# A vision tower: query weights folded into the keys, value weights applied behind the attention, a gated product kept in PSUM, a layer norm step on VectorE, a new order of steps

**Trace summary.** The page is one execution under the profiler, slowest core; times in us unless marked ns, Lnnn a source line. Parts: engine busy times, 40 slices in busy tenths (PEclk is TensorE's granted clock), DMA queues, the critical chain, the costliest instruction groups (busy, mean ns, idle before and its releaser), DMA issues.

```text
span 4990.0 us, 133115 instructions
## 1 busy us (share of the span) xinstructions
PE 4810.1 (96%) x46464; PEld 3290.4 (66%) x46464; DVE 4333.3 (87%) x9213; ACT 3681.1 (74%) x7425; POOL 2795.9 (56%) x4068
## 2 busy tenths in 40 slices
PE   1899999999999999999999999999999999999998
PEld 1566666666666666666666666666666666666665
DVE  5689889888888889889889889889888898888886
ACT  1677777777777777777777777777777777777774
POOL 1455555655655555555555555555555555555554
PEclk8899999999999999999999999999999999999999
DMA  2112112112112112111111111121121121121111
GB/s 89 36 44 65 54 45 66 52 47 66 50 49 66 50 50 63 51 51 57 54 53 56 51 59 56 50 59 56 50 59 56 48 61 56 46 64 55 44 46 48
DMA packets 240408, 272.07 MB, mean 55 GB/s; under 512 B 33153, under 2 KB 232584, under 8 KB 239496
## 3 DMA queue, kind: packets, MB, share of 16 engines
q1 hardware_dynamic: 239752, 263.57, 18.0%
HBM read 241.56 MB, written 21.27 MB: 53 GB/s over the span
## 4 chain that ended last, share of the span: by engine, by line
PE 89%; DVE 6%; issue 4%; DMA 1%; ACT 0%; SPq 0%; POOLq 0%; POOL 0%; DVEq 0%; ACTq 0%
PE bank_g L1179 15%; PE bank_u L1179 14%; PE ring L1179 7%; PE ring L1305 6%; PE ring L1263 5%; PE ring L1289 4%; PE bank_d L1453 3%; PE bank_d L1457 3%; PE bank_d L1456 3%; PE bank_d L1455 3%; PE bank_d L1454 3%; PE ring L1214 3%; PE ring L1192 2%; PE ring L1194 2%; PE ring L1193 2%
## 5 line engine op out<-in xcount | busy, mean ns | idle before, releaser
L639 POOL TENSOR_TENSOR hid<-ga,hid 128x394 f16<-128x394 f32 (+1 forms) x896 | 849.5, 948 | 667.0 <-ACT hid L846 553.2
L974 DVE TENSOR_REDUCE mx<-ring 100x4 f16<-100x788 f32 x768 | 751.1, 978 | 217.7 <-PE ring L1263 206.9
L1151 DVE SCALAR_TENSOR_TENSOR ga<-th,ga 128x394 f32<-128x394 f32 (+1 forms) x896 | 842.7, 940 | 30.7
L719 ACT ACTIVATE probs<-ring 100x800 f32<-100x800 f32 x768 | 620.6, 834 | 182.3 <-PE ring L1289 177.8
L1179 PE MATMUL bank_g<-xp,w_high 128*128 128x394 f16 x2688 | 745.1, 331 | 9.6 <-DVE ga L1128 8.6
L1179 PE MATMUL bank_u<-xp,w_high 128*128 128x394 f16 x2688 | 744.1, 331 | 0.8 <-DVE ga L1147 0.8
L830 ACT ACTIVATE th<-bank_g,half_gbias 128x394 f32<-128x394 f32 (+1 forms) x896 | 527.7, 589 | 237.8 <-PE bank_g L1179 228.4
L1179 PE MATMUL bank_g<-xp,w_low 128*128 128x394 f16 x1792 | 591.4, 330 | 0.0
L1179 PE MATMUL bank_u<-xp,w_low 128*128 128x394 f16 x1792 | 591.2, 330 | 0.0
L1147 DVE SCALAR_TENSOR_TENSOR ga<-bank_u,ubias,ga 128x394 f32<-128x394 f32 (+1 forms) x896 | 552.9, 617 | 39.7 <-PE bank_u L1179 28.6
L1128 DVE SCALAR_TENSOR_TENSOR ga<-bank_g,gbias,cs 128x394 f32<-128x394 f32 x768 | 474.0, 617 | 39.6 <-ACT th L830 26.1
(11 more groups left out here) (225 smaller groups left out, 13156.1 us busy)
## 6 DMA issues: line engine op xcount, KB each, us to landing
xin<-in_x SPq DMA_DIRECT2D x128, 600.0 KB, 4.6
cs<-gates_turned SPq DMA_DIRECT2D x512, 147.8 KB, 3.0
cs<-gates_turned SPq DMA_DIRECT2D x512, 98.5 KB, 3.1
cs<-gates_turned SPq DMA_DIRECT2D x512, 49.2 KB, 2.7
out<-res SPq DMA_DIRECT2D x64, 300.0 KB
qs<-mxt SPq DMA_DIRECT2D x256, 2.3 KB
probs<-in_w_split SPq DMA_DIRECT2D x1, 1728.0 KB, 8.8
gates_turned<-ct SPq DMA_DIRECT2D x64, 24.6 KB, 1.5
```

The costliest lines, as they stand in the source:

```text
L639: nc.gpsimd.tensor_tensor(hid[0:n, u % HID_SLOTS, 1, 0:FT], ub[u % 2][0:n, 0:FT], hid[0:n, u % HID_SLOTS, 0, 0:FT], ALU.subtract).then_inc ...
L719: nc.scalar.activation(probs[0:TR, 2 * j:2 * j + 2, :, :].rearrange("p h t n -> p h (t n)"), ring_both(("S2", a, j))[0:TR, :, 0:2 * TC], A ...
L974: nc.vector.tensor_reduce(mx[a][:, :, 2 * j:2 * j + 2].rearrange("p t y -> p y t"), ring_both(("S1", a, j))[0:TR, :, 0:2 * TC].rearrange(" ...
L1151: nc.vector.scalar_tensor_tensor(out=ub[u % 2][0:n, 0:FT], in0=th[u % 2][0:n, 0:FT], scalar=1.0, in1=ub[u % 2][0:n, 0:FT], op0=ALU.add, op ...
```

**Timings so far.**

| | before |
|---|---|
| time, median of 3 | 4995.67 us (4991.75 to 4995.75) |
| the profiled execution's own time, and its span | 4991.83 us, 4990.0 us |
| TensorE (PE) busy | 4810.1 us, 96% |
| TensorE weight load (PEld) busy | 3290.4 us, 66% |
| VectorE (DVE) busy | 4333.3 us, 87% |
| ScalarE (ACT) busy | 3681.1 us, 74% |
| GpSimd (POOL) busy | 2795.9 us, 56% |
| granted TensorE clock, mean | 0.992 of full speed |

**Reference program.**

```python
# images: 128, SEQ = 197 tokens, 12 heads of 16 columns
tokens = patches @ W_map.T + b_map            # class token and positions added
x = (tokens - mean) / sqrt(var + eps) * ln_w + ln_b
xh = x.reshape(n, SEQ, 12, 16)
q = einsum('bshd,hed->bshe', xh, Wq) + bq     # 16x16 weights for each head
k = einsum('bshd,hed->bshe', xh, Wk) + bk
v = einsum('bshd,hed->bshe', xh, Wv) + bv
att = softmax(einsum('bshd,bthd->bhst', q, k) / sqrt(16))
h = tokens + einsum('bhst,bthd->bshd', att, v).reshape(n, SEQ, 192)
h = h + linear_attention(layernorm(h))        # gelu(q) @ gelu(k.T @ v), projected
h = h + experts(layernorm(h))                 # 16 routed (4 taken) + 2 shared experts
# experts: (silu(x @ Wg + bg) * (x @ Wu + bu)) @ Wd, weighted and summed
```

**Patch.** Scores are `q.k`, with `q = Wq x + bq` and `k = Wk x + bk`. The change computes once, at the start, a matrix for each pair of heads from Wq, Wk and both biases (`folded`), multiplies the tokens' turned high and low parts by it to give the key side, and uses the turned tokens themselves as the query side. The stage Q is gone from TensorE, ScalarE and VectorE. The attention then sums the normalised tokens instead of the values, so that the stage V is gone from TensorE and ScalarE; the value weights and a column that carries the sum of the exponentials (`wv`, `VALUE` = 17 columns for each head) are applied where the heads were turned by an identity. The second step of the layer norms in front of the linear attention and of the experts goes from ScalarE (with two small steps on GpSimd) to VectorE. The up product of the experts, with bias and gate, is written back into `bank_u` instead of SBUF and read from there, and TensorE's next up product waits for the reader. The order of the steps is a new one. At the start, 44 small DMAs take the place of 25, the many small copies that built the query and key weights go, and six matmuls are added.

```diff
-PE_STAGES = dict(EM=1, MEAN=1, VAR=1, XT=2, Q=3, K=3, V=1, S1=6, MT=1, S2=6, PV=3, OT=2,
+PE_STAGES = dict(EM=1, MEAN=1, VAR=1, XT=2, K=3, S1=6, MT=1, S2=6, PV=3, OT=2,
...
-            def queries(i, a, k):
-
-                dve.wait_ge(sem["q_high"][a], nth("q_high", i, k))
-                tiles = qs[a][:, 2 * k:2 * k + 2, :]
-                nc.vector.scalar_tensor_tensor(out=tiles, in0=tiles, scalar=low_rows[:, 0:1], in1=two_tiles(("Q", a, k)),
-                                               op0=ALU.mult, op1=ALU.add).then_inc(sem["q_made"][a], 1)
...
+            def standardise(i, a, src, name):
+
+                dve.wait_ge(sem[name + "_rstd"][a], nth(name + "_rstd", i, RSQRT_STEPS - 1))
+                if used(i, a):
+                    dve.wait_ge(sem[name + "_low"][1 - a], nth(name + "_low", i - 1 + a, 1))
+                for t in range(2):
+                    nc.vector.tensor_scalar(xn[name][a][:, t, :], src[a][:, t, :], bna[name][a][:, t, 0:1], rs2[name][a][:, t:t + 1],
+                                            ALU.subtract, ALU.mult).then_inc(sem[name][a], 1)
...
-                nc.vector.scalar_tensor_tensor(out=ub[u % 2][0:n, 0:FT], in0=bank_u[0:n, 0:FT],
+                nc.vector.scalar_tensor_tensor(out=bank_u[0:n, 0:FT], in0=bank_u[0:n, 0:FT],
                                                scalar=ubias[0:n, m:m + 1], in1=ga[u % 2][0:n, 0:FT],
                                                op0=ALU.add, op1=ALU.mult).then_inc(pair_sem["upped"], 1)
...
                 nc.vector.scalar_tensor_tensor(out=ub[u % 2][0:n, 0:FT], in0=th[u % 2][0:n, 0:FT], scalar=1.0,
-                                               in1=ub[u % 2][0:n, 0:FT], op0=ALU.add, op1=ALU.mult
+                                               in1=bank_u[0:n, 0:FT], op0=ALU.add, op1=ALU.mult
                                                ).then_inc(pair_sem["hidden"], 1)
...
-            def project(stage, m):
...
-            def project_v(i, a, k):
...
+            def project(i, a, k):
...
+                    last = mm(ring_bank(step)[:, y * TC:(y + 1) * TC], wk[:, j, :], qs[a][:, j, :], start=True, stop=True)
+                last.then_inc(sem["K"][a], 1)
...
                 for g in range(3):
-                    last = nc.tensor.transpose(ring_bank(step)[0:TR, 128 * g:128 * g + 128],
-                                               ots[a][:, g, t * TR:(t + 1) * TR], ident32)
+                    last = mm(ring_bank(step)[0:TR, 4 * VALUE * g:4 * VALUE * (g + 1)], ots[a][:, g, t * TR:(t + 1) * TR],
+                              wv[:, g, :, :].rearrange("p y e -> p (y e)"), start=True, stop=True)
...
             def ffn_value(j, u, k):
                 if u >= 1:
-                    pe.wait_ge(pair_sem["upped"], nth("upped", j, u - 1))
+                    pe.wait_ge(pair_sem["hidden"], nth("hidden", j, u - 1))
```

More of the change, by code:

```diff
@@ L74 @@
             tanh=14, gated=14, upped=14, hidden=14, hidden_high=14, hidden_low=14, down=2, stored=1)
-READ_BY = dict(EM="tokens", MEAN="neg_mean", VAR="variance", XT="x_turned", Q="q_made", K="k_made",
-               V="v_made", S1="row_max", MT="max_turned", S2="probs", PV="heads_out", OT="heads",
+READ_BY = dict(EM="tokens", MEAN="neg_mean", VAR="variance", XT="x_turned", K="k_made",
+               S1="row_max", MT="max_turned", S2="probs", PV="heads_out", OT="heads",
                XT2="x2_turned", KV="kv", LQ="gelu_q", KVT="gelu_kv", GW="kv_proj", Y="h2",
@@ L98 @@
 ORDER_OF_STEPS = """
[L99 to L109, removed]
+    b.LN3A a.OT/0 a.OT/1 a.XT3 U/13 SPLIT/12 a.EM b.S2/0 HL b.XT3 a.LN2S a.EM_END b.S2/1 RT ROUTE/0 G/0
+    a.MEAN DN/10 b.S2/2 a.LN2A b.S2/3 U/0 DN/11 ROUTE/1 a.VAR DN/12 SPLIT/13 b.S2/4 b.S2/5 G/1 a.N1
+    ROUTE/2 ROUTE/3 a.XT2 b.PV/0 b.PV/1 b.PV/2 U/1 a.KV/0 a.XT b.OT/0 SPLIT/0 a.XT/1 CT b.OT/1 G/2
+    a.KV/1 CB/0 a.K/0 CB/1 a.K/1 SPLIT/1 b.LN2S DN/13 CB/2 a.K/2 CB/3 a.LQ U/2 b.LN2A b.EM DN/0 G/3
+    a.S1/0 b.EM_END a.KVT U/3 SPLIT/2 b.XT2 G/4 CB/4 SPLIT/3 a.S1/1 b.MEAN b.DT U/4 a.S1/2 a.KVM b.KV/0
+    G/5 a.S1/3 SPLIT/4 b.VAR DN/1 U/5 a.XS a.GW b.KV/1 G/6 CB/5 SPLIT/5 a.S1/4 a.DT b.LQ CB/6 U/6 CB/7
+    b.N1 a.S1/5 b.KVT G/7 a.Y b.XT a.MT U/7 CB/8 b.KVM b.XT/1 a.LN3S b.K/0 DN/2 SPLIT/6 G/8 b.K/1 b.K/2
+    b.GW DN/3 SPLIT/7 CB/9 U/8 DN/4 b.S1/0 a.S2/0 DN/5 G/9 b.Y U/9 SPLIT/8 b.S1/1 DN/6 CB/10 G/10 a.S2/1
+    b.S1/2 DN/7 U/10 b.S1/3 SPLIT/9 a.S2/2 G/11 a.S2/3 SPLIT/10 b.S1/4 DN/8 U/11 a.S2/4 b.LN3S a.S2/5
+    b.XS DN/9 G/12 b.S1/5 a.LN3A CB/11 a.PV/0 a.PV/1 a.PV/2 U/12 SPLIT/11 b.MT G/13
 """
@@ L393, in vit_tower @@
         xin_flat = [b[:, :, :].rearrange("p j n -> p (j n)") for b in xin]
-        qs_flat, ks_flat = ([b[:, :, :].rearrange("p j n -> p (j n)") for b in x] for x in (qs, ks))
         room = [probs_flat, hid_flat, xin_flat[0], xin_flat[1]]
-        kept = [(AT0, VW, qs_flat, AT0), (VW, SPLIT_A, ks_flat, VW), (0, AT0, (w_high, w_low), 0),
+        kept = [(0, AT0, (w_high, w_low), 0),
                 (SPLIT_A, SPLIT, (w_high, w_low), SPLIT_A - AT0)]
@@ L412, in vit_tower @@
         x16_flat = [b[:, :, :, :].rearrange("p x m n -> p (x m n)").bitcast(F32) for b in x16]
[L413 to L416, removed]
+        heads_of = [b[:, 0:4 * C].rearrange("p (j y e) -> p j y e", j=6, y=2) for b in kv]
+        folded = [ring_pair[0][:, 0, :].rearrange("p (j e) -> p j e", j=4), ring_pair[0][:, 1, 0:256].rearrange("p (j e) -> p j e", j=2)]
         staged += [(x16_flat[1][:, 3 * 128:3 * 128 + 2 * C].rearrange("p (m c) -> p m c", m=2),
@@ L427, in vit_tower @@
         CONSTS = 16 * 13
-        BIASES = 16 * (1 + 4 * 6)
-        POOL_CLEARED = 7
-        POOL_INIT = POOL_CLEARED + 4 + 3 + 8 + 10
+        BIASES = 16 * (24 + 8 + 12)
+        POOL_CLEARED = 3
+        POOL_INIT = POOL_CLEARED + 4 + 4 + 2 + 4 + 10
         @block.sync
@@ L448, in _ @@
             sp.wait_ge(pool_init, POOL_CLEARED)
[L449 to L456, removed]
+            for y in range(4):
+                r0 = HEAD_ROWS * (y // 2) + DH * (y % 2)
+                per_group = (w_split[r0:r0 + DH, VW:VW + C], bv[0:1, :])
+                for rows, of in zip((slice(32 * y, 32 * y + DH), slice(32 * y + DH, 32 * y + DH + 1)), per_group):
+                    sp.dma_start(wv[rows, :, y, 0:DH], of.rearrange("p (b c) -> p b c", b=3)[:, :, DH * y:DH * y + DH]
+                                 ).then_inc(biases_in, 16)
+                sp.dma_start(wv[32 * y + DH:32 * y + DH + 1, :, y, DH:VALUE],
+                             consts32[0:1, 0:1].unsqueeze(1).to_broadcast([1, 3, 1]), allow_slow_non_contiguous=True
+                             ).then_inc(biases_in, 16)
+            for m, (col, bias) in enumerate(((QW, bq), (KW, bk))):
+                for y in range(2):
+                    of_head = heads_of[m][DH * y:DH * y + DH, :, y, :]
+                    for j in range(6):
+                        r0, c0 = HEAD_ROWS * (j % 2) + DH * y, col + 96 * j + DH * y
+                        sp.dma_start(of_head[:, j, 0:DH], w_split[r0:r0 + DH, c0:c0 + DH].rearrange("e o -> o e"),
+                                     allow_slow_non_contiguous=True).then_inc(biases_in, 16)
+                    for copy in range(2):
+                        sp.dma_start(of_head[:, :, ONES + copy:ONES + copy + 1],
+                                     bias[DH * y:DH * y + DH, :].unsqueeze(2),
+                                     allow_slow_non_contiguous=True).then_inc(biases_in, 16)
             sp.wait_ge(init_done, 1)
@@ L515, in clear @@
                 pool.wait_ge(pool_init, cleared[0])
[L517 to L522, removed]
+            for rows in heads_of:
+                clear(rows[0:96, :, :, :], 0.0)
+            clear(wv[:, :, :, :], 0.0)
+            for y in range(2):
+                clear(heads_of[1][32 + 32 * y:33 + 32 * y, :, y, ONES:ONES + 1], 1.0)
+                clear(heads_of[0][32 + 32 * y:33 + 32 * y, :, y, MAX_ROW:MAX_ROW + 1], -1.0)
             for a in range(2):
@@ L526, in _ @@
                 clear(gkvm[a][64:128, 128:256], 0.0)
[L527 to L532, removed]
+            rows = of_heads(0)
+            clear(rows[:, :, ONES:MAX_ROW], 1.0)
+            clear(rows[:, :, MAX_ROW:], 0.0)
+            for block in range(4):
+                clear(low_rows[32 * block:32 * block + 32, :], -1.0 if block % 2 == 1 else 0.0)
             clear(sm[:, :, 16:20], SENTINEL)
@@ L561, in low_of_x @@
                 pool.wait_ge(sem["normed"][a], nth("normed", i))
-                nc.gpsimd.tensor_tensor(x3[a][:, :, :, 32:64], xb[a][:, :, :].rearrange("p t (j c) -> p t j c", c=32),
-                                        x3[a][:, :, :, 0:32], ALU.subtract).then_inc(sem["x_low"][a], 1)
+                rows = of_heads(a)
+                nc.gpsimd.tensor_tensor(rows[:, :, DH:2 * DH], vp[a][:, :, :, 0:DH].rearrange("p t h d -> p (t h) d"),
+                                        rows[:, :, 0:DH], ALU.subtract).then_inc(sem["x_low"][a], 1)
             def residual(i, a, t):
```

(96 more changed lines are left out.)

76 lines of the change are left out of this document (36 added, 40 removed).

**Predicted.** The prediction took TensorE to bound the kernel: 4996 us less about 240 us leaving its path gives 4756 us, and 14 us for new waits gives 4770 us. The range was 4705 to 4850 us, faster by over 0.2% with 0.92.

**After the run.** Slower: a run takes 1.7% more time than it did.

The changed kernel took 5079.47 us (median of 3, 5066.3 to 5079.81) against 4995.67 us: a ratio of 1.0167, 95% interval 1.015 to 1.0184. It is slower by 1.7%. The profiled execution of it took 5079.47 us, with a span of 5077.7 us.

What follows compares the result with a forecast made beforehand.

Steps and rivals of the forecast that it cites:

- the turned heads: Attention heads on TensorE: still fp32, same stationary operand, 68 columns in place of 128; their 117.3 us counted as saving 10 us.
- 240 us: TensorE's path: about 240 us leave it through queries, values, the values' wait and the turned heads.
- 14 us for new waits: Added to the time for new waits, above all for `bank_u`, held until the second gate product is done.
- TensorE bounds the kernel, what counts is its time that goes.: TensorE bounds every stage touched: busy 96% of the span, 89% of the chain that ended last; its removed time counts first.
- Queries, values and the values' wait: TensorE: 103 us of query projections, 89.8 us of values' matmuls and 37.3 us of wait before them go.
- VectorE keeps up: VectorE, 87% busy before, comes to about 4030 us, 85% of the shorter span.
- The second gate product: VectorE: reading PSUM at 617 ns instead of SBUF at 913 ns, 896 of them save up to 265 us.
- the layer norms' step: VectorE: the second step adds 512 operations on 100x192, at most 358 ns each, 183 us.
- The strongest way to a slower end: TensorE waits some 0.4 us for `bank_u` in 896 units, VectorE's queue running late: about 5110 us; any slower end 0.06.

**Why the prediction was wrong.**

The main cause of the slower time is in none of the parts that compute. SyncE issues the DMAs of a list of steps in order. It stores a pair's result at b.DT, the step that makes image b's result, and waits there for image a's as well; the new order puts a.DT, which makes that one, 18 steps behind b.DT, and SyncE stood there for 1017 us in all, 15.9 us in a pair. Behind the store stood the DMA that spreads a unit's routing weights over the partitions for VectorE's gate product, with only 15 steps left until that unit. VectorE waited 241.2 us for such spreads (9.7 us before), 183.7 us of it for that one, and TensorE 173.4 us for VectorE to release the gate's bank (9.6 us before). In the wait that was looked at closely, TensorE stood for 2.1 us and then worked for 3.6 us at a granted clock of 0.54. With the store alone issued at the later of the two steps the kernel took 4919.0 us instead of 5079.5 us; with the two image loads put behind the spreads as well (below: the repaired kernel), 4904.8 us, 1.7% faster than the kernel before. Without this one flaw the change is a gain, but a smaller one than was forecast: 4904.8 us still lies outside the predicted 4705 to 4850 us, and there the turned heads are the largest term that was wrong.

The forecast of 4770 us was 4996 us less 240 us, plus 14 us for new waits. Point by point:

- **"TensorE bounds the kernel, what counts is its time that goes."** Right as far as it went: in the repaired kernel the chain that ended last runs through TensorE for 90%, in the changed kernel for 75%. But the sum counted matmuls and one wait, and gave 14 us to all waits that a new order of some 160 steps could make. That is the step that failed: in the changed kernel TensorE's idle time grew by 151 us. The new order was treated as if it kept every transfer's slack, and SyncE's list was not read at all, though a.DT and b.DT change places in the new list of steps.
- **Queries, values and the values' wait, 230 us together.** Right: with SyncE's list repaired the projections cost 108.4 us instead of 206.8 us (98 us, 103 us were forecast), the values' 89.8 us are gone, and so is the wait of 37 us.
- **The turned heads save 10 us.** Wrong in sign: they cost 49 us more, 166.7 us against 117.3 us. Fewer columns did not make the fp32 matmul cheaper than the fp32 turn with the same stationary operand: the matmul is two instructions of 108.5 ns, the turn one of 153 ns. With an identity in place of the value weights, which are then left out, the repaired kernel took 4865.7 us instead of 4904.8 us. A row of the kernel before could have told it: the attention's fp32 products are listed with two records for each matmul of the program, 6144 for 128 images of 24 matmuls each, the turns with one.

```profile
L1305 PE MATMUL ring<-probs,vp 100*32 100x200 f32 (+1 forms) x6144 | 293.6, 339 | 0.2 <-issue 0.2
```

- **VectorE keeps up, at about 4030 us.** Only the size was off: 4179.0 us. The second gate product saved 336 us (265 us forecast), the layer norms' step cost 318.7 us (183 us at most), and some steps that the sum took as unchanged grew, the one that writes `keep` by 50.4 us and the one that writes `xa` by 25.5 us. Whether VectorE was the brake was tried: with that step back on ScalarE VectorE was busy 392 us less and the time fell by 32 us only, to 5047.0 us, while its wait for the spreads grew to 364.5 us. So VectorE's load was not the brake.
- **The strongest way to a slower end, a wait for the up product's bank.** It was the wrong bank: 1.3 us in the changed kernel. It does come when the changed kernel keeps the old order of steps (80.0 us, in a kernel of 5040.3 us), so the mechanism is real, and in the new order it is all but absent. The bank that was waited for is the gate's.

What the repaired kernel still lacks of 4770 us can be read from the two traces, span 4902.7 us against 4990.0 us, a fall of 87 us. TensorE's busy time fell by 114 us: the queries took 98 us and the values 90 us off, and the heads added 49 us, the turns of the tokens 11 us, the second scores 9 us and the embedding 7 us. Its idle time grew by 27 us: the values' wait (37 us) and 23 us at the start are gone, 44 us at the gate's bank and 37 us in front of the second scores, in 63 waits for which the profile shows no releaser, have come. What those 37 us wait for stays open.

The Trainium skill states, in DMA: Bandwidth & Descriptors, section Anatomy of one DMA — SWDGE (gpsimd) path, that DMA engines wait on no semaphore and that any such wait happens on the issuing sequencer before dispatch. SyncE's trace of the changed kernel agrees with the second half: it issued nothing between 2511.02 and 2527.55 us, while it stood at the store, and right behind that the store, a load and six spread transfers.

**What to carry to other kernels.**

When a change reorders the work, read every in-order queue in the new order, the queue of DMA issues too: look for a step that waits for something that now comes later, and for what stands behind it with little time left. A hold in such a queue is free as long as the transfers behind it land in time: one of 5.1 us in each pair, put into the kernel before, cost nothing, and no gate product waits for what stands behind the 11.0 us that are left in the repaired kernel, while the 15.9 us of the new order, with a spread behind them that is needed 15 steps on, cost 160 us in all. Price an fp32 matmul from a row of an fp32 matmul, not from a turn by an identity.

**What the runs showed of the hardware.**

- A standstill of TensorE of 2.1 us was followed by 3.6 us at a granted clock of 0.54. With the store moved, the same matmuls took 47.6 us less busy time.
- VectorE's `tensor_scalar` on 100x192 fp32 has a median of 376 ns and a longest of 2191 ns. The long ones stand beside GpSimd's work. Timelines of the changed kernel, VectorE and then GpSimd:

```profile
2557.28 2.46 DVE L971 TENSOR_SCALAR xn_ln_<-h,bna_ln,rs_ln 100x192 f32<-100x192 f32 x2
```

```profile
2556.87 2.47 POOL L610 TENSOR_TENSOR x<-xin,x 128x1200 f16<-128x1200 f32 x1 [1.14 <-ACT x L777]
```

  The first of the two steps lasts 2.17 us, until 2559.45 us, 0.11 us after GpSimd's ends; the second one overlaps no part of GpSimd's and ends at 2559.74 us. Of the 512 steps 386 take 0.37 to 0.38 us; the other 126 take 0.62 us or more, and each of these overlaps an instruction of GpSimd and ends behind its end, in the median by 0.12 us. The Trainium skill, SBUF — State Buffer, section Terms, says that VectorE and GpSimd take a shared port pair exclusively and for a whole instruction; these lines agree with it, and no run here tried it by itself.
- Busy time of TensorE can hide short standstills. In the old order of steps and with the repaired list the changed kernel has the same matmuls at the same full clock in its middle, and their groups' busy times agree within some 10 us, yet TensorE's busy time is 4794.4 us in the one and 4696.0 us in the other. A record of the gate's or the down product's matmul lasts 0.33 us and the next one begins 0.17 us after it, so a next matmul that is late by less than the difference leaves no gap in the union of the records. That this makes up the 98 us is argued, not measured.
